# First pair's keys and queries by head in column tiles, fp32 scores in four row tiles, and new instruction orders

**Trace summary.** How to read it: one execution, slowest core, us unless ns; L and a number is a source line. 1 busy time by engine, 2 the same in 40 slices (tenths; PEclk the granted TensorE clock), 3 DMA queues, 4 the chain that set the end, 5 groups by cost and what they waited for, 6 DMA issues and landing times. The chain is left out here.

```text
span 393.7 us, 10225 instructions
## 1 busy us (share of the span) xinstructions
PE 329.2 (84%) x3310; PEld 289.8 (74%) x3310; DVE 324.4 (82%) x981; ACT 245.4 (62%) x690; POOL 261.9 (67%) x304
## 2 busy tenths in 40 slices
PE   4463588997989898978996999989988997997775
PEld 3253467886889688867986889879887896996552
DVE  2659766899879998999998699999999879868535
ACT  2163246454855778677785497689677855864764
POOL 3258876898786689887895469678987692242010
PEclk9998557999999999999998599999999999999688
DMA  5942612303310312033002031033011000000000
GB/s 148 321 138 87 193 42 67 95 2 101 91 41 2 107 42 83 16 115 115 2 14 75 7 101 50 2 98 117 4 28 29 29 2 13 3 28 13 0 10 21
DMA packets 34421, 24.15 MB, mean 61 GB/s; under 512 B 3616, under 2 KB 32064, under 8 KB 34368
## 3 DMA queue, kind: packets, MB, share of 16 engines
q1 hardware_dynamic: 33648, 23.30, 19.9%
q10 hardware_dynamic: 720, 0.20, 0.2%
HBM read 16.15 MB, written 7.34 MB: 60 GB/s over the span
## 5 line engine op out<-in xcount | busy, mean ns | idle before, releaser
L1128 PE MATMUL ps_z<-m_xhi,w_hi 128*128 128x256 f32 x240 | 75.3, 314 | 9.6 <-DVE m_h L1591 5.1
L905 POOL TENSOR_TENSOR attn<-attn,head_inv 128x1024 f32<-128x1024 f32 x32 | 75.7, 2371 | 5.8 <-DVE head_inv L1566 5.7
L1388 PE MATMUL ps_d<-wdn,m_h 128*128 128x128 f32 x512 | 70.8, 282 | 6.7 <-DVE y L1615 5.6
L1388 PEld LDWEIGHTS ps_d<-wdn,m_h 128*128 128x128 f32 x512 | 63.1, 193 | 10.8 <-issue 6.1
L1130 PE MATMUL ps_z<-m_xlo,w_hi 128*128 128x256 f32 x240 | 69.0, 288 | 0.0
L1129 PE MATMUL ps_z<-m_xhi,w_lo 128*128 128x256 f32 x240 | 69.0, 287 | 0.0
L984 ACT ACTIVATE m_tanh<-ps_z 128x256 f32<-128x256 f32 x120 | 45.7, 382 | 24.4 <-PE ps_z L1130 24.0
L1128 PEld LDWEIGHTS ps_z<-m_xhi,w_hi 128*128 128x128 f32 x240 | 46.9, 195 | 16.2 <-issue 7.3
L858 POOL TENSOR_TENSOR m_h<-m_u,m_z 128x256 f32<-128x256 f32 x56 | 42.0, 755 | 23.7 <-DVE m_u L1583 22.5
L1583 DVE SCALAR_TENSOR_TENSOR m_u<-m_tanh,ps_z 128x256 f32<-128x256 f32 x120 | 48.3, 411 | 6.2 <-ACT m_tanh L984 5.6
L898 POOL TENSOR_TENSOR tree<-tree 128x256 f32<-128x256 f32 (+2 forms) x90 | 45.4, 504 | 7.1
(11 more groups left out here) (274 smaller groups left out, 802.5 us busy)
## 6 DMA issues: line engine op xcount, KB each, us to landing
rows_dram<-qk_parts SPq DMA_DIRECT2D x16, 192.0 KB, 2.6
k_rows<-rows_dram SPq DMA_DIRECT2D x16, 192.0 KB
q_rows<-rows_dram SPq DMA_DIRECT2D x16, 192.0 KB
w_raw<-in_w SPq DMA_DIRECT2D x2, 1024.0 KB, 8.6
rows_dram<-qk_parts SPq DMA_DIRECT2D x16, 128.0 KB, 2.7
x_in<-in_x SPq DMA_DIRECT2D x8, 128.0 KB, 2.4
ct_in<-in_ctx_t SPq DMA_DIRECT2D x8, 128.0 KB, 2.3
rows_dram<-qk_parts SPq DMA_DIRECT2D x16, 64.0 KB, 1.6
```

The costliest lines, as they stand in the source:

```text
L905: pool.tensor_tensor(e, e, head_inv[:, u % 2].unsqueeze(1).to_broadcast([P, HEADS, HALF]), ALU.mult).then_inc(s_attn, 1)
L1128: pe.matmul(dst, hi_w, hi_x, start=start, stop=False)
L1388: last = pe.matmul(ps_d[:, b * P:(b + 1) * P], m_h[:, m % 4, b * P:(b + 1) * P], wdn[:, m], start=(k == 0), stop=(k == TPE - 1))
```

**Starting point.**

| what | us |
|---|---|
| median of three runs (lowest, highest) | 390.79 (389.9, 393.92) |
| profiled execution: time, span | 395.47, 393.7 |
| mean granted TensorE clock in it | 0.931 of full speed |
| PE busy | 329.2 (84%) |
| DVE busy | 324.4 (82%) |
| POOL busy | 261.9 (67%) |
| ACT busy | 245.4 (62%) |
| DMA moved | 24.15 MB |

**Computes.**

```python
def _L0_xattn_ref(KEY, VALUE, QUERY, Wk_w, Wk_b, Wq_w, Wq_b, Wv_w, Wv_b, Wo_w, Wo_b):
    ...
    k = _split_heads(KEY @ Wk_w.T + Wk_b, nh)          # B, 16, S, 8
    q = _split_heads(QUERY @ Wq_w.T + Wq_b, nh)
    v = _split_heads(VALUE @ Wv_w.T + Wv_b, nh)
    score = jnp.einsum('bhij,bhkj->bhik', k, q) / jnp.sqrt(jnp.asarray(dh, k.dtype))
    attn = jax.nn.softmax(score, axis=1)               # over the 16 heads
    out = jnp.einsum('bhik,bhij->bhjk', attn, v)
    ...
    return out @ Wo_w.T + Wo_b
...
x = x + jnp.tanh(g_xattn[0]) * _L0_xattn_ref(ctx_1024, ctx_1024, _layernorm(x), ...)
x = x + jnp.tanh(g_ffn[0]) * _L0_ffn_ref(_layernorm(x), ...)     # 8 experts, top 2, 128 -> 256 -> 128
x = x + jnp.tanh(g_xattn[1]) * _L1_xattn_ref(_layernorm(x), ctx_1024, ...)
x = x + jnp.tanh(g_ffn[1]) * _L1_ffn_ref(_layernorm(x), ...)     # 128 -> 512 -> 128, quantized
```

**Modification.** For the first pair alone, keys and queries are projected straight into a by-head layout: sixteen fp32 matmuls of 8 output rows each for `k` and for `q`, in four column tiles, so that head rows lie on partitions 0-7, 32-39, 64-71 and 96-103 of four PSUM banks. ACT and DVE each evict half of them as fp32, with biases in the same layout (one more small DMA). The scores of one batch are sixteen fp32 matmuls of K=8 in four row tiles, for all 128 query columns, written to four banks (the two score banks and the two expert banks). The first pair's split into bf16 parts, its stores and its fetches are left out. The other pairs do as before. All tables of order are new; so are the order of the weight loads and the number and place of the filler matmuls (`warm_s`: from 48 groups of four to 39, and 48 single ones ahead of the first projection).

```diff
+FIRST_FILLS = 3
...
 ONCE = {
-    "sp.w_moe": 517,
-    "sp.w_out": 235,
-    "sp.w_fin": 2214,
-    "sp.w_ffn": 94,
-    "sp.w_late": 4110,
-    "act.w_hi": (2879, 2206, 6450, 2300),
-    "act.gate_hi": 2804,
-    "act.th": 1165,
-    "pool.w_lo": (2315, 2721),
-    "pe.w_total": 867,
-    "dve.qkv_scale": (374, 677),
-    "dve.w_lo": (5099, 7034),
-    "dve.gate_lo": 4166,
-    "dve.w_small": 4174,
-    "dve.w_abs": 689,
-    "dve.w_scale": 1219,
-    "dve.w_round": (1680, 1858, 1924),
-    "dve.w_clip": (2097, 2549),
-    "dve.bias_parts": 1274,
-    "act.wo_scale": 2745,
-    "pe.warm_f": (34654, 34675, 34697, 34718, 34740, 34762, 34783, 35165, 35211, 36096, 36118, 36242, 36481, 36524),
-    "pe.warm_g": (36503, 36570, 36591, 36613, 36635, 36656, 36678, 36699, 36721, 36743, 36764, 36786, 36807, 36829),
-    "pe.warm_s": (271, 315, 360, 405, 673, 718, 1100, 1145, 1190, 2369, 2413, 2458, 2681, 2725, 2854, 2876, 2899, 2921, 2943, 2966, 3166, 3189, 3211, 3233, 3256, 3278, 3301, 3323, 3345, 3825, 4918, 5497, 5520, 5542, 5686, 6038, 6532, 6555, 6577, 6600, 6622, 6644, 6667, 6807, 8559, 8729, 9456, 9479),
+    "sp.w_moe": 1008,
+    "sp.w_out": 84,
+    "sp.w_fin": 420,
+    "sp.w_ffn": 840,
+    "sp.w_late": 756,
+    "act.w_hi": (2949, 2751, 3048, 2850),
+    "act.gate_hi": 3147,
+    "act.th": 576,
+    "pool.w_lo": (2856, 3324),
+    "pe.w_total": 2056,
+    "dve.qkv_scale": (399, 424),
+    "dve.w_lo": (3906, 4023),
+    "dve.gate_lo": 3178,
+    "dve.w_small": 1187,
+    "dve.w_abs": 1879,
+    "dve.w_scale": 2453,
+    "dve.w_round": (2756, 2875, 2995),
+    "dve.w_clip": (3190, 3413),
+    "dve.bias_parts": 595,
+    "act.wo_scale": 595,
+    "pe.warm_f": (32515, 32537, 33483, 33505, 33549, 33571, 33593, 33615, 33661, 33683, 33808, 33830, 33852, 33874),
+    "pe.warm_g": (35058, 35126, 35148, 35170, 35192, 35237, 35259, 35281, 35303, 35325, 35347, 35368, 35390, 35412),
+    "pe.warm_s": (2471, 2495, 2519, 2543, 2567, 2591, 2615, 2639, 2663, 2687, 2711, 2735, 2759, 2783, 2807, 2831, 2855, 2879, 2903, 2927, 2951, 2975, 2999, 3023, 3047, 3071, 3095, 3119, 3143, 3167, 3191, 3215, 3239, 3263, 3287, 3311, 3335, 3359, 3383),
...
-        ps_sc = bank("ps_sc", (P, 2, 512))
-        ps_z = [bank("ps_z0"), bank("ps_z1")]
+        ps_s = bank("ps_s", (P, 4, 512))
+        ps_sc = ps_s[:, 0:2]
+        ps_z = [ps_s[:, 2], ps_s[:, 3]]
...
-        def key_bank(p):
-
-            return ps_z[0] if p.first else ps_a
+        first_rows = attn[:, 1, 0].rearrange("p (n m t) k -> p n m (t k)", n=2, m=HEADS // 4)
+
+        def first_bank(n, m):
+
+            return ((ps_d, ps_g), (ps_f, ps_a))[n][m // 2][:, (m % 2) * TOK:(m % 2 + 1) * TOK]
+
+        def unit_scores(p, u):
+
+            if p.first:
+                k0 = HALF * (u % 2)
+                return ps_s[:].rearrange("p g (m k) -> p (g m) k", k=P)[:, :, k0:k0 + HALF]
+            return ps_sc.rearrange("p a (h k) -> p (a h) k", k=HALF)
...
+                        if (p := due(now, "sp.store_parts", 3 * n + r)) and not p.first:
+
+                            sp.wait_ge(done, p.count(1, 1) if r == 0 else p.before().count(1, 1))
...
+                    if (p := due(now, "sp.fetch_rows", n)) and not p.first:
+                        sp.wait_ge(parts_out[n], p.before().count(48, 48))
...
+            act.dma_start(bqk_first[:], A["bqk_first"]).then_inc(w_b, 16)
...
+                        if p.first:
+                            if n:
+                                act.wait_ge(c_bq, 2)
+                            else:
+                                act.wait_ge(w_b, 48)
+                            for m in range(2):
+                                last = act.activation(first_rows[:, n, m], first_bank(n, m), ACT.Identity,
+                                                      bias=bqk_first[:, 1 - n, m:m + 1])
+                            last.then_inc(s_p1[n], 1)
+                            continue
...
+            heads_of = wqkv_raw[:].rearrange("e n (a j h) -> e n a h j", a=2, h=HEADS // 2)
+
+            def first_projection(n, tokens):
+
+                for m in range(HEADS // 4):
+                    for g in range(4):
+                        last = pe.matmul(first_bank(n, m)[g * QUAD:g * QUAD + DH], heads_of[:, 1 - n, g // 2, 4 * (g % 2) + m],
+                                         tokens, start=True, stop=True, tile_position=(0, g * QUAD))
+                return last
...
+                        if p.first:
+                            if u % 2:
+                                continue
+                            if b:
+                                pe.wait_ge(s_shift, 2)
+                            else:
+                                for n in range(2):
+                                    pe.wait_ge(s_p1[n], 1)
+                                    pe.wait_ge(s_rest[n], 1)
+                            for m in range(HEADS // 4):
+                                for g in range(4):
+                                    r = slice(g * QUAD, g * QUAD + DH)
+                                    last = pe.matmul(ps_s[:, g, m * P:(m + 1) * P], first_rows[r, 0, m, b * P:(b + 1) * P],
+                                                     first_rows[r, 1, m, b * P:(b + 1) * P], start=True, stop=True,
+                                                     tile_position=(g * QUAD, 0))
+                            last.then_inc(s_score, 2)
+                            continue
...
+                        pe.wait_ge(c_misc, 5)
+                        for to in (ps_f, ps_g, ps_a, ps_d) * FIRST_FILLS:
+                            for k in range(4):
+                                pe.matmul(to[:, k * P:(k + 1) * P], ident_bf[:], ident_bf[:], start=True, stop=True)
                         pe.wait_ge(w_k, 16)
+                        pe.wait_ge(ld_c[0], 16)
+                        first_projection(0, ct_in[:, 0]).then_inc(s_proj[0], 1)
+                        continue
...
+                    if p.first:
+                        first_projection(1, a_x[:]).then_inc(s_proj[1], 1)
+                        continue
...
+                    pe.wait_ge(s_rest[0], 1)
...
-                        if p.first and k == 0:
-                            pe.wait_ge(s_rest[0], 1)
-                        if p.first and k == 1:
-                            pe.wait_ge(s_vd, 2)
+                        if p.first and k < 2:
+                            pe.wait_ge(s_shift, 4)
...
+                        sc = unit_scores(p, u)
...
+                        if p.first:
+                            dve.wait_ge(s_proj[n], 1)
+                            if n:
+                                dve.wait_ge(c_bq, 2)
+                            else:
+                                dve.wait_ge(w_b, 48)
+                            for m in range(2, 4):
+                                last = dve.tensor_scalar(first_rows[:, n, m], first_bank(n, m),
+                                                         bqk_first[:, 1 - n, m:m + 1], None, ALU.add)
+                            last.then_inc(s_rest[n], 1)
+                            continue
```

The table of order for the scores, one row for each unit and one number for each pair, shows the pattern of all of them:

```diff
     "pe.scores": (
-        (2770, 4746, 7363, 11030, 15247, 18214, 22902, 26370),
-        (3125, 5111, 7678, 11749, 15797, 18732, 23358, 26733),
-        (3437, 5565, 8896, 12474, 16481, 20219, 23815, 27627),
-        (3784, 5985, 9547, 13448, 17189, 21473, 24620, 28391),
+        (1181, 3569, 6487, 9706, 13054, 16975, 20904, 24792),
+        (0, 3912, 6946, 10171, 13716, 17584, 21508, 25307),
+        (1845, 4386, 7732, 10587, 14753, 18971, 22515, 26528),
+        (0, 4772, 8142, 11254, 15317, 19623, 23119, 26934),
     ),
```

More of the change, by code:

```diff
@@ L64 @@
+    "sp.load_res": (966, 4313, 7470, 10852, 14802, 17648, 22229, 25777),
+    "sp.load_f": (336, 10191, 13468, 18050, 21677, 26907, 30119, 33103),
+    "sp.store": (16236, 19689, 23685, 28268, 30685, 33854, 35410, 36459),
     "pool.part3": (
-        (952, 2955, 5846, 9534, 12665, 16879, 20874, 24648),
-        (1309, 3523, 6529, 9923, 13792, 17068, 22004, 25451),
+        (0, 1528, 5305, 8323, 11614, 15936, 18992, 23144),
+        (0, 2006, 5377, 8742, 11982, 16035, 20041, 23679),
     ),
     "pool.head_sum": (
[4 rows of a table removed]
[4 rows of a table added]
@@ L95 @@
-    "act.a_norm": (689, 2090, 5444, 8631, 11935, 15818, 19137, 23489),
-    "act.a_x": (937, 2397, 5724, 9277, 12830, 16591, 20625, 24429),
+        (6260, 9797, 13150, 17140, 21182, 24756, 28116, 31416),
+        (6382, 9919, 13522, 17360, 21327, 24947, 28875, 31715),
+    ),
+    "act.a_norm": (468, 1267, 4603, 6426, 9970, 13337, 17642, 19998),
+    "act.a_x": (889, 1531, 4905, 8354, 11512, 15635, 19383, 23330),
     "act.part1": (
-        (765, 2168, 5522, 8858, 12471, 16094, 19978, 24128),
-        (964, 2424, 6198, 9532, 13451, 16901, 21205, 25098),
+        (806, 1375, 4665, 7965, 11371, 15416, 18456, 22875),
+        (1074, 1704, 5015, 8463, 11694, 15757, 19599, 23481),
@@ L116 @@
```

(166 more changed lines are left out.)

98 lines of the change are left out of this document (29 added, 69 removed), and 266 rows, old and new, of the table WHEN.

**Estimate beforehand.** The prediction took the long middle as full, with DVE busy 75.60 and PE 72.04 of 80 us, so only the shortened start would gain: 390.8 - 6.5 = 384.3 us, between 379 and 391.

**After the run.** Run time went up by 4.9%.

The changed kernel took 411.49 us (median of 10 runs, 408.57 to 414.86), the kernel before beside it 391.36 us (389.25 to 395.0). The ratio is 1.0493, with a 95% interval from 1.0439 to 1.0547: about 5% slower. Ratios here leave disturbed, longer runs of either kernel out, so they can differ a little from the quotient of the medians, and since the profiled execution of the kernel before (395.47 us) was such a longer one, the distance read from the two traces (411.6 - 393.7 = 17.9 us) is some 2 us smaller than that of the medians (20.1 us).

A forecast was written before the change was run, and what follows sets the result against it.

The forecast's parts named there:

- The scores come 11 to 12 us earlier: Start, first pair: without split, stores and fetches, first scores come near 15 us instead of 26.35, 11 to 12 us earlier.
- Of that 5 us are taken back, and 6.5 stay at the first expert matmul: First pair's attention: POOL's `w_lo` (4.88 us), some rounding and weight work move in, costing 5 us; 6.5 us stay.
- The middle hands the gain on, since its work is unchanged, and the new orders count for nothing: Middle and end: the 6.5 us pass through as they are; new orders there counted as nothing.
- The strongest way to the other side: Around 20 us, before experts and middle: PE clock longer at 0.50, engine waits, about 395 us; slower by over 1%: 0.11.

**Why the prediction was wrong.**

The forecast was 384.3 us, faster by 6.5; measured was 411.49 us, slower by 20. It went through three steps, and it named one rival.

**The scores come 11 to 12 us earlier.** Right in the number, with some luck: they began at 14.69 us instead of 26.35, 11.7 us earlier. The sixteen narrow matmuls of the query projection took 1.9 us (11.09 to 13.01 us), as forecast with 2. But projection, eviction and scores of one batch were put at 3 us together, and they took 4.8 us (11.09 to 15.86 us), 3.6 of them before the first score. That the projection began at 11.09 us and not at 11.90, as in the kernel before, made up for part of it.

**Of that 5 us are taken back, and 6.5 stay at the first expert matmul.** Wrong: all of it was taken back, and the first expert transposes began at 58.4 us against 58.1. The term was sized on GpSimd's 4.88 us for the rest of the weights (`w_lo`), of which 0.9 us lay behind the first scores anyway (it ran from 22.33 to 27.21 us). But VectorE was the engine that filled up: busy 9.80, 10.00 and 9.96 of 10 us from 20 to 50 us, 29.8 us in all against 22.3 in the kernel before; GpSimd's sum rose from 23.0 to 24.9 us. In the kernel before it used its wait for the first scores to reduce and round the weights of the second feed-forward. In the changed kernel these steps lie within the first pair's attention, and three of them, beside GpSimd, took three to five times as long. The timeline of VectorE (start us, duration us) shows it, first in the changed kernel, then in the one before:

```profile
21.37 1.74 DVE L1546 TENSOR_REDUCE wabs<-wf_raw 128x3 f32<-128x1536 f32 x1
...
31.49 2.15 DVE L1562 TENSOR_SCALAR wf_r<-wf_raw,wscale 128x512 f32<-128x512 f32 x1
...
34.02 2.10 DVE L1562 TENSOR_SCALAR wf_r<-wf_raw,wscale 128x512 f32<-128x512 f32 x1
...
38.30 0.95 DVE L1566 TENSOR_SCALAR wf_r<-wf_r 128x1536 f32<-128x1536 f32 x1
...
39.63 2.63 DVE L1569 TENSOR_SCALAR wf_q<-wf_r 128x1536 bf16<-128x1536 f32 x1
```

```profile
8.89 1.75 DVE L1486 TENSOR_REDUCE wabs<-wf_raw 128x3 f32<-128x1536 f32 x1 [1.05 <-DMA wf_raw<-in_wd]
...
17.54 0.49 DVE L1502 TENSOR_SCALAR wf_r<-wf_raw,wscale 128x512 f32<-128x512 f32 x1
...
18.75 0.87 DVE L1502 TENSOR_SCALAR wf_r<-wf_raw,wscale 128x512 f32<-128x512 f32 x2
...
19.89 0.95 DVE L1506 TENSOR_SCALAR wf_r<-wf_r 128x1536 f32<-128x1536 f32 x1
...
21.74 0.95 DVE L1509 TENSOR_SCALAR wf_q<-wf_r 128x1536 bf16<-128x1536 f32 x1
```

The five of the changed kernel and its first `wf_r` (0.49 us) make 10.06 us; in the kernel before the same six steps took 5.01 us, between 8.89 and 22.69 us. GpSimd is held as well: two multiplications by the inverse took 6.16 us (38.31 to 44.47) instead of 4.66, beside the last two of these steps. VectorE's stalls, the time by which held steps exceed short rows of their kind, were 7.1 us before 58 us, in the kernel before 1.4. With the old order put back behind the first expert transposes, and the new start kept, the kernel took 392.59 us against 391.3, so the new start with its path brought no gain that these runs show. That the reduction and the rounding are what took most of the start's gain is read from the trace; no run moved them. GpSimd counts in the start too: with its multiplication by the inverse cut to 2 of 16 heads the transposes came 2.5 us earlier in the changed kernel (55.9 us) and 3.1 us earlier in the one before (55.0 us).

**The middle hands the gain on, since its work is unchanged, and the new orders count for nothing.** This is the step that failed, and its term is the main cause of the result: the new order behind the first expert transposes, counted as nothing, cost 18.9 us. Putting the old order back there, and nothing else, brought the kernel from 411.49 to 392.59 us. Putting the new order there into the kernel before (without the filler matmuls behind that point) made it 417.19 us. The work is unchanged, the durations are not: a small VectorE step with all operands in SBUF that meets a GpSimd operation lasts until that operation ends, 2.38 us instead of some 0.2. These stalls add up to 40.2 us against 12.5, and to 33.1 against 11.1 behind the first expert transposes. Cutting GpSimd's long operations in pieces took 7.9 us from the changed kernel and nothing from the one before (391.76 against 391.3). With GpSimd's multiplication by the inverse cut to 2 of 16 heads in both kernels, their distance fell from 20.1 to 8.1 us. So 8 to 12 of the 20 us are shown to go with GpSimd's long operations and the stalls beside them; for the other 8 us the cause stays open: the stalls that were left fit them in size, and TensorE's lower clock may have a part. VectorE was busy for 75.60 of 80 us in the middle of the kernel before, so most of a stall passes into the time: each us of it went with 0.80 to 0.93 us in three pairs of kernels.

**The strongest way to the other side** was named as a low TensorE clock and waits between engines, with about 395 us. The direction was there, but the cost was double, and the part that experiments tie to a cause, held VectorE steps, is not in it. The granted clock did fall (0.898 against 0.931 over the whole span; 0.89 against 0.99 from 60 to 200 us), and PE's busy time rose by 8.1 us against the kernel with the old order behind the start. The clock came back to 0.99 as soon as the old order was back. It fell behind stretches in which PE had gaps, and while it was low VectorE had gaps in its turn, as these two stretches of the changed kernel show:

```profile
136.00:146.70 10.70, 7.46 (x84) 6.61 (x82) 10.27 (x35) 6.20 (x17) 7.36 (x9) 1.00 0.32 97
146.70:153.60 6.90, 5.62 (x27) 5.20 (x26) 5.85 (x20) 3.60 (x13) 5.21 (x6) 0.51 0.07 28
```

The columns are the stretch, its length, the busy us of PE, PEld, DVE, ACT and POOL, the granted clock, the DMA share and GB/s. So the clock fell as a consequence of the order, and by these rows it adds to the cost. But the time that went with the stalls was not the clock's: behind the first expert transposes the changed kernel spent 24.4 us more at the lower level than the one before, 28.6 us more when both had GpSimd's operations in pieces, and 34.4 us more when both had the multiplication for 2 of 16 heads, while the distance in time halved. How much of the 20 us goes through the clock, no run separated.

What the profile before could have told: its own group means. `m_rs` had 342 ns where the same operation on the same shape, `f_rs`, had 150, and a single row of it took 1.75 us at 91.52 us, from within a GpSimd multiplication to its end:

```profile
L1443 DVE SCALAR_TENSOR_TENSOR f_rs<-f_mv,f_rs 128x2 f32<-128x2 f32 x8 | 1.2, 150 | 0.4 <-POOL f_rs L836 0.4
```

```profile
90.91 2.35 POOL L905 TENSOR_TENSOR attn<-attn,head_inv 128x1024 f32<-128x1024 f32 x1
...
91.52 1.75 DVE L1443 SCALAR_TENSOR_TENSOR m_rs<-m_mv,m_rs 128x2 f32<-128x2 f32 x1
```

With VectorE busy for 75.60 and GpSimd for 64.40 of 80 us in the middle, that made the order of the two engines a term of the sum, not a zero.

**What to carry to other kernels.**

When a diff reorders engines whose work stays, compare a step's mean with its shortest row in the profile: where small VectorE steps from SBUF sometimes take microseconds, their place beside long GpSimd operations is a cost of the order, and a schedule that takes each step at a fixed duration can't see it. Before counting time freed at the start as a gain, add up the work of the busiest engine of the next stretch that had been lying in the gap: here all 11.7 us were gone 44 us later. Cutting a long GpSimd operation in pieces is a partial repair where such meetings can't be avoided (7.9 of 20 us here, at 0.15 us for each further piece), and useless where there are few.

**What the hardware showed.**

- A small VectorE step with all operands in SBUF (`m_rs`, two numbers per partition) and the GpSimd multiplication beside it ended within 0.01 us of each other (300.99 and 300.98 us). With the multiplication in four pieces a step of the same size (`tprob`) was held for one piece (0.76 us), and the next step for the piece after (0.68 us).
- It goes both ways: two subtractions of VectorE (`w_lo`, 2.34 us for both) ran from 45.54 to 47.88 us, and GpSimd's addition that began at 46.79 us took 2.22 us instead of 1.27.
- VectorE steps that read PSUM (`m_u` 413 ns against 411 in the kernel before), reductions (`g_pmax` 674 against 673), reciprocals (`head_inv` 542 against 538) and batch-norm statistics (`m_st` 281 against 279) were not held.
- Scores with K=8 in four row tiles, sixteen fp32 matmuls for one batch, took 1.17 us at a granted clock of 1.00, and 2.09 us for the other batch at 0.50.
- TensorE's granted clock went between its two levels with the order of the instructions alone: from 60 to 200 us its mean was 0.89 in the changed kernel and 0.99 with the old order put back behind the first expert transposes.
